# Four edge passes of a graph network: rows gathered by tile into a ring of slots instead of by step

**Profile.** How to read it: one execution, slowest core, us unless ns; L and a number is a source line. 1 busy time by engine, 2 the same in 40 slices (tenths; PEclk the granted TensorE clock), 3 DMA queues, 4 the chain that set the end, 5 groups by cost and what they waited for, 6 DMA issues and landing times. The chain is left out here.

```text
span 17267.3 us, 242888 instructions
## 1 busy us (share of the span) xinstructions
PE 7962.3 (46%) x37085; PEld 7190.7 (42%) x37086; DVE 9130.0 (53%) x26656; ACT 4649.1 (27%) x18585; POOL 12579.1 (73%) x13216
## 2 busy tenths in 40 slices
PE   5444433334555555555533333333333444444443
PEld 4444433334455555555323333333333444444443
DVE  4333333334677777777667777533335444444444
ACT  2222222223222222222322111100002444444443
POOL 7777777776777777777567777777755777777775
PEclk9999999999555555555555555555555555555655
DMA  3111111112333333333421111111102222222222
GB/s 83 42 42 42 41 27 26 26 26 51 92 85 85 85 85 85 85 85 85 143 75 26 26 26 40 36 26 26 26 18 52 54 53 53 53 53 53 53 53 46
DMA packets 723790, 937.61 MB, mean 54 GB/s; under 512 B 304550, under 2 KB 333412, under 8 KB 721566
## 3 DMA queue, kind: packets, MB, share of 16 engines
q0 software_dynamic: 423856, 454.56, 15.3%
q1 hardware_dynamic: 299762, 481.39, 8.9%
HBM read 722.90 MB, written 205.81 MB: 54 GB/s over the span
## 5 line engine op out<-in xcount | busy, mean ns | idle before, releaser
L880 POOL DMA_INDIRECT l_rows<-t_d,l_idx_st x3232 | 3105.9, 961 | 1090.4 <-issue 967.2
L1303 POOL DMA_INDIRECT gat_rows<-t_d,gat_idx_st x3232 | 3062.7, 948 | 1019.0 <-issue 954.1
L655 POOL DMA_INDIRECT l_rows<-in_x,l_idx_st x3232 | 3061.7, 947 | 994.5 <-issue 973.8
L1893 POOL DMA_INDIRECT p_rows<-x_d,p_idx_st x3232 | 3061.8, 947 | 993.0 <-issue 958.5
L892 PE MATMUL l_ps<-l_rows,l_oh 128*128 128x64 f32 x6464 | 1482.7, 424 | 2651.1 <-DMA l_rows<-t_d,l_idx_st 1346.6
L667 PE MATMUL l_ps<-l_msg,l_oh 128*128 128x65 f32 x6464 | 1482.5, 421 | 2310.3 <-DVE acc L455 1659.7
L892 PEld LDWEIGHTS l_ps<-l_rows,l_oh 128*128 128x128 f32 x6464 | 1409.0, 330 | 2725.5 <-issue 2572.8
L667 PEld LDWEIGHTS l_ps<-l_msg,l_oh 128*128 128x128 f32 x6464 | 1409.2, 330 | 2393.4 <-DVE acc L455 2180.7
L455 DVE TENSOR_TENSOR acc<-acc,l_ps 128x65 f32 x3232 | 723.7, 224 | 2599.4 <-DVE acc L455 1804.3
L1407 PE MATMUL gat_ps<-gat_msg,gat_oh 128*128 128x72 f32 x6464 | 1488.3, 425 | 1059.5 <-DVE gat_msg L1467 1059.5
L1407 PEld LDWEIGHTS gat_ps<-gat_msg,gat_oh 128*128 128x128 f32 x6464 | 1408.9, 330 | 1175.9 <-DVE gat_tot L1487 1142.8
(11 more groups left out here) (329 smaller groups left out, 11779.0 us busy)
## 6 DMA issues: line engine op xcount, KB each, us to landing
cur_d<-gat_cur SPq DMA_DIRECT2D x404, 288.0 KB
gat_keyrow<-keyb_d SPq DMA_DIRECT2D x404, 256.0 KB
p_keyrow<-keyb_d SPq DMA_DIRECT2D x404, 256.0 KB, 3.3
l_rows<-in_x,l_idx_st POOLq DMA_INDIRECT x3232, 2.4
gat_rows<-t_d,gat_idx_st POOLq DMA_INDIRECT x3232
l_rows<-t_d,l_idx_st POOLq DMA_INDIRECT x3232, 2.4
p_rows<-x_d,p_idx_st POOLq DMA_INDIRECT x3232
t_d<-mi_tab SPq DMA_DIRECT2D x49, 1024.0 KB, 4.2
```

Source lines behind the costliest of these rows:

```text
L655: pool.indirect_dma_start(rows[:, r, s, :], None, table, bass.IndirectOffsetOnAxis(idx_st[:, r, s:s + 1], 0)).then_inc(s_rows[r], 16)
L880: pool.indirect_dma_start(rows[:, r, s, :], None, table, bass.IndirectOffsetOnAxis(idx_st[:, r, s:s + 1], 0)).then_inc(s_rows[r], 16)
L1303: pool.indirect_dma_start(rows[:, r, s, :], None, m.t1_d, bass.IndirectOffsetOnAxis(idx_st[:, r, s:s + 1], 0)).then_inc(s_rows[r], 16)
L1893: pool.indirect_dma_start(rows[:, r, s, :], None, m.x3_d, bass.IndirectOffsetOnAxis(idx_st[:, r, s:s + 1], 0)).then_inc(s_rows[r], 16)
```

**Old kernel.**

| what | value |
|---|---|
| measured time, median of three | 17,275.4 us |
| profiled execution / its span | 17,269.35 us / 17,267.3 us |
| GpSimd (POOL) busy | 12,579.1 us, 73% |
| VectorE (DVE) busy | 9,130.0 us, 53% |
| TensorE (PE) busy | 7,962.3 us, 46% |
| ScalarE (ACT) busy | 4,649.1 us, 27% |
| 16 DMA engines, share of q0 (indirect) and q1 | 15.3% and 8.9% |

**Task.**

```python
m = h[src] * w                                    # layer 0, mean over dst
agg = jax.ops.segment_sum(m, dst, num_segments=N_NODES)
...
alpha = exp_z / norm[r]                           # layer 1, softmax per src, 4 heads
aggr = jax.ops.segment_sum(alpha[:, :, None] * Ws, r, num_segments=n)   # Ws = Wn[s]
...
msg = msg + h_src * mask @ weight[r]              # layer 2, 16 edge types, h_src = feat[src]
out = jax.ops.segment_sum(msg, dst, num_segments=feat.shape[0])
...
e = jnp.exp(jnp.where(score > 0, score, ALPHA * score))                 # layer 3, 2 heads
h_prime = jax.ops.segment_sum(e[:, None] * inputs[col], row, num_segments=n)
```

**Modification.** Each tile is gathered once a pass, in tile order, into a ring of 16 groups of eight slots (20 in the last pass). The schedule writes for each step its tile's slot and, for each group, the number of tile groups that must have landed; the engines that read a row load the slot into a register. In the first and the last pass the ring is filled while the schedule is made. A slot is refilled when the steps that may still read it are done: a tile group's steps lie at most 13 groups (`LAG`) later. In the attention pass ScalarE copies each group's rows from the slots into the old four-group buffer. The schedules read all indices with plain loads, turn them on TensorE, and pick a step's tile by a 0/1 matrix product; they have no gathers left. The loops are unrolled by the ring's 16 or 20 groups, and the layer-0 node products are loaded in blocks after the first pass instead of in it.

```diff
+TGROUPS = -(-TILES // U)
+TROWS = TGROUPS * U
+LAG = (WINS - 1 + U - 1) // U
...
+class Ring:
+    def __init__(self, nc, m, name, width, groups, ctx):
...
+        self.groups, self.slots, self.ahead = groups, groups * U, groups - LAG
...
+    def gather(self, pool, table, g, q):
+        for s in range(U):
+            signal = None
+            if s == 3 and since(g, 1):
+                pool.wait_ge(self.s_rows[(q - 1) % RINGS], rows_in(g - 1, (q - 1) % RINGS))
+                alone(pool)
+                signal = self.s_landed
+            pool.indirect_dma_start(self.rows[:, q * U + s, :], None, table, bass.IndirectOffsetOnAxis(self.idx[:, q, s:s + 1], 0),
+                                    engine_sem=signal).then_inc(self.s_rows[q % RINGS], 16)
...
+    def fill(self, pool, table):
+        pool.wait_ge(self.s_first, 1)
+        for g in range(self.groups):
+            self.gather(pool, table, g, g)
+
+    def go_on(self, pool, table, s_used):
+        def body(g, q):
+            pool.wait_ge(self.s_staged, g - self.groups + 1)
+            alone(pool)
+            pool.wait_ge(s_used, g - self.groups + LAG + 1)
+            alone(pool)
+            self.gather(pool, table, g, q)
...
+    def stage(self, act, idx, n, r):
+        if since(n, self.groups - self.ahead) and not (isinstance(n, int) and n + self.ahead >= TGROUPS):
+            g = n + self.ahead
+            act.wait_ge(self.s_landed, g - self.groups + 1)
+            alone(act)
+            act.copy(self.idx[:, (r + self.ahead) % self.groups, :], idx[:, bass.ds(g * U, U)]).then_inc(self.s_staged, 1)
+
+    def wait_for(self, eng, m, n):
+        eng.wait_ge(self.s_landed, eng.value_load(m.needrow[0:1, bass.ds(n, 1)], min_val=1, max_val=TGROUPS))
+
+def slots_of(nc, m, engine, ring, n):
+    return nc.values_load_multi_w_load_instructions(m.slotrow[0:1, bass.ds(n * U, U)], [engine], min_val=0, max_val=ring.slots - 1)[1]
...
 (step_plan)
             pool.iota(kint[:], [[P, CHUNKS]], base=0, channel_multiplier=1).then_inc(s_k, 1)
-            pool.wait_ge(s_plan, TILE)
-            for g in range(CHUNKS):
...
-                for r, a in zip(rows, arrays):
-                    pool.indirect_dma_start(r[0:n, g % RG, :], None, a.rearrange("(t p) -> t p", p=P),
-                                            bass.IndirectOffsetOnAxis(m.tileq[0:n, g:g + 1], 0)).then_inc(s_rows[g % RG], 16)
+            ring.fill(pool, table)
...
 (first_pass, ScalarE)
+                slots = slots_of(nc, m, mybir.EngineType.Activation, ring, n)
+                ring.wait_for(act, m, n)
...
-                for s in range(U):
-                    ins = act.activation(msg[:, r % 2, s, 0:D], rows[:, r, s, :], ACT.Copy, scale=w_st[:, r, s:s + 1])
+                for s, slot in enumerate(slots):
+                    row = ring.rows[:, bass.ds(slot, 1), :].rearrange("p o d -> p (o d)")
+                    ins = act.activation(msg[:, r % 2, s, 0:D], row, ACT.Copy, scale=w_st[:, r % RINGS, s:s + 1])
                 ins.then_inc(s_msg, 1)
+                ring.stage(act, idx, n, r)
...
 (first_pass, GpSimd)
-            def body(n, r, first, last):
-                pool.wait_ge(s_staged, n + 1)
-                if not first:
-                    pool.wait_ge(s_msg, n - RINGS + 1)
-                alone(pool)
-                for s in range(U):
-                    pool.indirect_dma_start(rows[:, r, s, :], None, table,
-                                            bass.IndirectOffsetOnAxis(idx_st[:, r, s:s + 1], 0)).then_inc(s_rows[r], 16)
-            turns(pool, body)
+            ring.go_on(pool, table, s_msg)
...
 (attention_pass, ScalarE)
+            def take_rows(n, r):
+                slots = slots_of(nc, m, mybir.EngineType.Activation, ring, n)
+                ring.wait_for(act, m, n)
+                if since(n, RINGS):
+                    act.wait_ge(s_msg, n - RINGS + 1)
+                for s, slot in enumerate(slots):
+                    ins = act.copy(rows[:, r, s, :], ring.rows[:, bass.ds(slot, 1), :].rearrange("p o w -> p (o w)"))
+                ins.then_inc(s_rows, 1)
...
                 if since(n, 3):
                     carry(*ago(n, r, 3))
+                take_rows(n, r)
+                ring.stage(act, idx, n, place)
...
 (attention_pass, GpSimd; the second edge pass has the same two calls, with s_mm)
+            ring.fill(pool, m.t1_d)
+            ring.go_on(pool, m.t1_d, s_rows)
...
 (pass_3, GpSimd)
+            ring.go_on(pool, m.x3_d, s_msg)
```

More of the change, by code:

```diff
@@ L216, in copy, with sb, close @@
         act.copy(self.out[:, g % 2, 0:n * self.PAIR], self.pm[:, 0:n * self.PAIR]).then_inc(self.s_made, 1)
-def step_plan(nc, m, to, arrays, relate, pens, own=None):
+class Ring:
+    def __init__(self, nc, m, name, width, groups, ctx):
+        def sb(n, shape, dt=F32):
+            return ctx.enter_context(nc.sbuf_tensor(f"{name}_{n}", shape, dt))
+        self.groups, self.slots, self.ahead = groups, groups * U, groups - LAG
+        assert groups % RINGS == 0 and self.ahead >= 3
+        self.rows, self.spare = sb("rows", [P, groups * U, width]), sb("spare", [P, width])
+        self.idx = sb("tiles", [P, groups, U], U32)
+        self.s_rows = [m.sem.keep(f"{name}_rows_in{r}") for r in range(RINGS)]
+        self.s_spare = m.sem.keep(f"{name}_spare_in")
+        self.s_landed, self.s_first, self.s_staged = [m.sem(f"{name}_{n}") for n in ("landed", "first_staged", "staged")]
+    def gather(self, pool, table, g, q):
[7 more added lines that the diff above has]
+                                    engine_sem=signal).then_inc(self.s_rows[q % RINGS], 16)
+    def close(self, pool, table):
+        g = TGROUPS - 1
+        pool.wait_ge(self.s_rows[g % RINGS], rows_in(g, g % RINGS))
+        alone(pool)
+        pool.indirect_dma_start(self.spare[:], None, table, bass.IndirectOffsetOnAxis(self.idx[:, g % self.groups, U - 1:U], 0),
+                                engine_sem=self.s_landed).then_inc(self.s_spare, 16)
+        pool.wait_ge(self.s_spare, 16)
+    def fill(self, pool, table):
[7 more added lines that the diff above has]
+            pool.wait_ge(s_used, g - self.groups + LAG + 1)
+            alone(pool)
+            self.gather(pool, table, g, q)
+        n = TGROUPS // self.groups
+        with pool.Fori(1, n) as i:
+            for q in range(self.groups):
+                body(i * self.groups + q, q)
+        for g in range(n * self.groups, TGROUPS):
+            body(g, g % self.groups)
+        self.close(pool, table)
+    def stage(self, act, idx, n, r):
[6 more added lines that the diff above has]
+        eng.wait_ge(self.s_landed, eng.value_load(m.needrow[0:1, bass.ds(n, 1)], min_val=1, max_val=TGROUPS))
@@ L222, in step_plan @@
+def slots_of(nc, m, engine, ring, n):
+    return nc.values_load_multi_w_load_instructions(m.slotrow[0:1, bass.ds(n * U, U)], [engine], min_val=0, max_val=ring.slots - 1)[1]
+def step_plan(nc, m, to, arrays, ring, table, pens, own=None):
     with ExitStack() as ctx:
@@ L230, in step_plan @@
[L230 to L235, removed]
+        limit, ones = sb("limit", [P, T]), sb("ones", [LP, P], BF16)
@@ new lines, in step_plan @@
+        kint, kf, kb, moves, spread = sb("kint", [P, CHUNKS], I32), sb("kf", [P, CHUNKS]), sb("kb", [P, CHUNKS]), sb("moves", [P, T]), sb("spread", [P, STEPS])
+        past, tilerow = spread[:, 0:CHUNKS * T].rearrange("p (c t) -> p c t", t=T), spread[:]
+        below = spread[0:LP, :].bitcast(BF16)[:, 0:LC * T].rearrange("a (b t) -> a b t", t=T)
+        win, prev, void, tile, base, same = [sb(n, [P, CHUNKS]) for n in ("win", "prev", "void", "tile", "base", "same")]
+        tileT, slotF, sameT, winT, slotT, needT = [spread[0:CHUNKS, k * P:(k + 1) * P] for k in range(6)]
@@ L254, in size, with pair, batch, here @@
             return min(P, STEPS - g * P)
-        def turned(b):
-            return (nums[0][:, b], first[:, b]) if relate else (nums[0][:, b],)
+        def pair(g):
+            return [c for c in (g - 1, g) if 0 <= c < TC]
+        def batch(j):
+            k, i = j // NB, j % NB
+            return k, range(i * BATCH, min(TC, (i + 1) * BATCH))
+        def here(c):
+            return P if c < TC - 1 else TAILS
         @block.gpsimd
@@ L279, in _, with take @@
             dve.memset(ones[:], 1.0).then_inc(s_pens, 1)
+            dve.memset(m.tab_u[:, :, TILES:TROWS], 0).then_inc(s_pens, 1)
+            def take(j):
+                k, cs = batch(j)
+                dve.wait_ge(s_turned, j + 1)
+                n = sum(here(c) for c in cs)
+                dve.tensor_copy(m.tab_u[:, k, cs[0] * P:cs[0] * P + n], pd[:, j % 2, 0:n]).then_inc(s_taken, 1)
+            dve.wait_ge(s_raw[0], 16)
+            lc(dve.tensor_copy(num[1][:, 0:BATCH], raw[1][:, 0:BATCH]))
             link(dve.tensor_scalar(limit[:], m.row[:, 0:T], float(P), float(P), ALU.mult, ALU.add))
@@ L282, in _ @@
             link(dve.tensor_copy(lastf[:], lasti[:]))
```

(184 more changed lines are left out.)

277 lines of the change are left out of this document (146 added, 131 removed).

**Outcome.** The kernel now needs 5.3% more time.

The kernel takes 18,181.14 us, the median of three runs (18,180.94 to 18,188.62), against 17,275.4 us before. The ratio is 1.0526, with a 95% interval of 1.0502 to 1.055: about 906 us slower. The span of the profiled execution is 18,179.3 us.

The account below looks back on a forecast made before the run. GpSimd's gathers were taken to bound all four passes; gains of 200, 110, 100 and 110 us take 17,275 to 16,755 us, plus 25 us for added waits: 16,780 us, with 16,620 to 17,010 us in 8 of 10 cases.

Parts of the forecast that it names:

- gathering at 10 us a group of eight paces all four passes: All four edge passes: GpSimd sets the pace at about 1.25 us a gather, whatever the consumers do.
- 104 gathers fewer a pass: All four passes: 391 groups of eight instead of 404 save 130 us a pass, 520 us in four.
- The first three passes: First, attention and third pass: gains of 200, 110 and 100 us, the second held down by the attention pass's little room.
- GpSimd's idle time after the fill: First pass: GpSimd idle 85 us until 14 groups of steps are used, at some 6 us a group.
- The predicted risk in the attention pass: Attention pass: ScalarE's copies and loads exceed its idle window, pacing at about 12 us a group; 0.09 chance of slower overall.
- The price put on that risk: Whole kernel: about 17,500 us if ScalarE's copies and loads pace the attention pass at about 12 us a group.
- the last pass's term: Last pass: 110 us faster, with 160 gathers moved into the schedule and some 105 us of idle after the fill.
- The strongest way to a slower kernel: Attention pass: ScalarE's row copies and register loads exceed its 4.0 us window, giving about 17,500 us; 0.09 chance of slower overall.

**Why the prediction was wrong.**

**The main cause: in the last pass the change put more serial work on VectorE than it had room for.** The prediction was 16,780 us, 495 us faster; the kernel became 906 us slower. It assumed that gathering at 10 us a group of eight paces all four passes whatever the engines that use the rows do, and checked that only for the attention pass. In the last pass VectorE itself reads each step's score columns from a slot of the ring that a register names. Before the change it stood waiting before that read for 529.1 us in 404 groups, 1.3 us each. That was all its room, and the new work, in four parts, is larger: VectorE needs about 13 us a group now, where it needed 8.7, and paces the pass. Summed over the pass, before and after:

| VectorE in the last pass | before, us | after, us | difference, us |
|---|---|---|---|
| idle before the first score operation: eight slot registers loaded | 0.5 | 587.9 | +587 |
| the add of the score columns, one operation or eight | 72.7 | 466.6 | +394 |
| idle before that add: wait for rows; after, mostly the load of the number of tile groups that must have landed | 529.1 | 396.6 | -133 |
| idle at the start of a group: the turn of the loop | 30.6 | 279.4 | +249 |
| idle before the adds to the windows | 1,700.3 | 1,739.1 | +39 |

The differences add up to 1,136 us, of the 1,285 us by which the last schedule and pass grew (the three passes before them became 373 us faster). Another 113 us lie before the pass: VectorE's first instruction of it came 108 us after the last schedule began and now comes 221 us after, 6 us behind the fill of 160 tiles, for which the schedule now waits; this stays (221 us) when VectorE's new work is taken away.

**It was shown by taking that work away.** With ScalarE copying the two score columns of each row into a small buffer, so that VectorE needs no slot register, no number to wait for and one add, the kernel took 16,821.95 us: 1,359 us less than the change as made, and 2.6% faster than the kernel before. Putting back the eight register loads alone, unused, made it 17,117.84 us. So the loads are serial time of VectorE, 1.5 us a group. With VectorE's loop made eight groups long instead of four, and nothing else, the change as made took 18,016.48 us, 165 us less: the turn is paid once per turn.

**The refill rule was not the cause, nor was TensorE's clock.** The profile after the change shows GpSimd waiting 1,338 us for ScalarE's staging copy (the indices of the tiles that are to be gathered next), which reads like a ring that is too short. Right after the fill, with 20 groups gathered and GpSimd idle, VectorE already needed 12 us a group. With VectorE relieved and the ring as it is, that wait fell to 137.8 us. TensorE's granted clock over the whole kernel fell from 0.65 to 0.53 with the change, but it is 0.53 in the relieved, faster kernel too, and in the last pass it was 0.59 before, 0.57 after and 0.59 in the relieved kernel.

**What was right.** The gather kept its 0.95 us and, where it waits for no other engine, 0.30 us of issue, so that 104 gathers fewer a pass pay. The first three passes were predicted 200, 110 and 100 us faster, and gained 159, 107 and 107 us. In the first pass GpSimd's idle time after the fill was sized at 85 us and measured 101.7 us. The predicted risk in the attention pass didn't come: ScalarE's eight copies of rows took 522.4 us in 404 groups, 1.3 us for eight and not the predicted 2.7: one took 243 ns and not 335, and they overlap. (Eight of the scalings of 335 ns overlapped in the kernel before as well, 814.8 us in 404 groups or 2.0 us for eight.) The price put on that risk, about 17,500 us, was itself short: 2 us more in each of 404 groups are 808 us on top of 16,780 us. The sum without VectorE's added work, 16,780 us, lies 42 us from the 16,822 us measured once that work was moved; there the last schedule and pass gain 75 us where 110 us were forecast.

**The step that failed** is the last pass's term. It was counted as a gain of 110 us from GpSimd's side alone, with VectorE's register loads and split adds there put at nothing and without a reason; its loss was 1,285 us. The strongest way to a slower kernel was named for the wrong pass and the wrong engine: the copies of ScalarE in the attention pass, not the register loads of VectorE in the last one. The page before held a hint at their price: before its adds to the windows, where VectorE already loaded eight window registers a group, it was idle 1,295.3 us under "issue", waiting for no other engine, 3.2 us in each of 404 groups. No run separates the loads in that time from the rest of it.

**One part is smaller than it looked.** With ScalarE waiting for the landed rows in VectorE's place the kernel took 17,975.94 us, 205 us less instead of an expected 440 us. The load of one number cost 0.8 us a group (396.6 to 67.8 us of idle time); the loop's turn took back about 100 us of that and the idle time at the slot registers 39 us. Why they grew is open.

**What to carry to other kernels.**

Before a bottleneck is relieved, or its ring is changed, list for each engine that reads from it what it will do newly in one period, register loads and split operations too, and set that against the time it now waits for the bottleneck; here 1.3 us of room met 4.1 us of new work (the growth of 1,136 us and the 529.1 us of room that it filled, in 404 groups). A register that names a buffer belongs on the engine that has time: with ScalarE's eight loads and copies in the last pass, GpSimd was again idle there mostly by its own issue (845.1 of 1,096.6 us), so they didn't pace it. And a long wait of the producer for a "free slot" says nothing of the ring until it is known what paces the engine that frees it.

**What the runs showed of the hardware that was not expected.**

Register loads on VectorE were dear: eight from one row took 1.4 to 1.6 us (587.9 to 627.3 us in 404 groups), one alone about 0.8 us (329 us). They stood in full as idle time of VectorE; only a wait that came behind them could shrink for it (from 323.9 to 14.0 us in all). The Trainium skill, "Runtime: NRT & Kernel Launch", section "Instruction fetch mechanics", gives about 200 ns a register, speaking of loads from HBM. The eight loads here, from the core's own SBUF, come out near that (605.0 us / 404 / 8 = 0.19 us); the single one is above it.

The turn of VectorE's loop in the last pass cost 0.3 us before the change and 2.9 us after it (279.4 us in 97 turns); 3.9 us with the number loaded elsewhere, and 0.3 us with the scores copied by ScalarE. With 48 turns of eight groups the total halved. In the 3,000 us of the last pass from 14,500 us on after the change, the queue that fetches instructions moved 3.31 MB:

```profile
q14 instruction: 404, 3.31, 0.4%
```

In 13,700 to 16,700 us before, the view of the queues has no such line. The same section of the Trainium skill says that a taken branch to code outside the instruction memory's present window stalls until it is fetched; that fits the once-per-turn cost. The packets follow VectorE's loop. From 14,500 to 16,700 us of five kernels:

| kernel | packets of that queue | groups begun | packets a group | mean idle time at a turn |
|---|---|---|---|---|
| after the change | 297 | 170 | 1.75 | 2.9 us |
| the number loaded by ScalarE | 309 | 177 | 1.75 | 3.9 us |
| eight groups in a turn of VectorE's loop | 263 | 174 | 1.51 | 2.9 us |
| the scores copied by ScalarE | 170 | 224 | 0.76 | 0.3 us |
| the same, with the eight loads put back | 159 | 213 | 0.75 | 0.3 us |

The third differs from the first in VectorE's loop alone, so at least the packets that it saves are VectorE's code. The three kernels whose turn is dear have 0.75 to 1 packet a group more than the other two, about four in a turn of four groups. Whose the remaining 0.75 are, and at what size of the loop the fetching begins, no run here shows.

TensorE's granted clock fell in the first pass, and the pass was not slower for it: it gained 159 us. Two stretches of the first pass, after the change (us, then busy us of PE, PEld, DVE, ACT and POOL, then the granted clock, DMA share and GB/s):

```profile
165.00:200.00 35.00, 0.02 (x1) 0.02 (x2) 7.47 (x11) 3.22 (x18) 17.15 (x19) 0.50 0.24 76
...
400.00:1000.00 600.00, 295.19 (x1320) 281.18 (x1320) 211.18 (x960) 155.80 (x690) 453.62 (x480) 0.50 0.19 43
```

And the same stretches before:

```profile
165.00:200.00 35.00, 8.09 (x37) 7.88 (x37) 15.18 (x47) 5.08 (x28) 26.09 (x28) 1.00 0.79 282
...
400.00:1000.00 600.00, 294.90 (x1318) 280.89 (x1317) 209.99 (x959) 155.33 (x690) 454.05 (x480) 1.00 0.18 42
```

While the fill outlasted the schedule TensorE did almost nothing (0.02 us in 35), and its granted clock was at 0.50 (1.2 GHz) there and in the rest of the pass, where before it had been at 1.00 (2.4 GHz). TensorE's busy time for the same work was the same at either level, 295.19 and 294.90 us, as far as a trace shows it in which the ends of matmuls are modelled.
